# Swin block in fp32: P times v takes the twelve heads of one window, then the twelve of the other

## The edit

The loop over the two windows moves from the innermost place of the nest to the outermost. The same 24 matmuls are issued with the same operands, the same outputs and the same single semaphore increment behind the last; only their order differs. Before, successive matmuls alternate between the two halves of the array's rows, and the group of 32 output partitions changes with every second one. After, the first twelve stand in the lower half of the rows and the next twelve in the upper half, and the group of 32 output partitions changes with every one.

```diff
@@ probs_times_v
                 eng.nop(nofuse=True)
-                for c in range(CH):
-                    for r in range(4):
-                        for w in range(2):
+                for w in range(2):
+                    for c in range(CH):
+                        for r in range(4):
                             keys, dims = slice(PAD * w, PAD * w + TOK), INNER // CH * c + HEAD_DIM * r
                             last = eng.matmul(o_ps[32 * r:32 * r + 32, w, TOK * c:TOK * c + TOK],
                                               v_sb[keys, b.ring(2), p, dims:dims + HEAD_DIM],
```

## The computation

```python
def _window_attention(x, w_qkv, pos_emb, w_out, b_out):
    x = jnp.roll(x, (-disp, -disp), axis=(1, 2))
    q, k, v = jnp.split(x @ w_qkv, 3, axis=-1)
    q, k, v = (part(q), part(k), part(v))          # b, heads, windows, 49, 32
    dots = jnp.einsum('bhwid,bhwjd->bhwij', q, k) * HEAD_DIM ** (-0.5)
    dots = dots + pos_emb[rel[..., 0], rel[..., 1]]
    dots = dots.at[:, :, -nw:].add(ul)
    dots = dots.at[:, :, nw - 1::nw].add(lr)
    attn = jax.nn.softmax(dots, axis=-1)
    out = jnp.einsum('bhwij,bhwjd->bhwid', attn, v)
    ...
    out = out @ w_out + b_out
    return jnp.roll(out, (disp, disp), axis=(1, 2))

def swin_block(...):
    x = x + _window_attention(_ln(x, ln1_g, ln1_b), w_qkv, pos_emb, w_out, b_out)
    h = _ln(x, ln2_g, ln2_b)
    h = jax.nn.gelu(h @ w_mlp1 + b_mlp1) @ w_mlp2 + b_mlp2
    return x + h
```

## Where the time went without the edit

| what | value |
|---|---|
| time, median of 3 runs | 2740.3 us (2738.58 to 2741.93) |
| the profiled execution's own time | 2738.89 us |
| its span in the trace | 2737.1 us |
| mean granted TensorE clock | 0.997 of full speed |
| busy: TensorE matmul (PE) | 2700.9 us, 99% |
| busy: TensorE weight load (PEld) | 2453.3 us, 90% |
| busy: VectorE (DVE) | 2190.3 us, 80% |
| busy: GpSimd (POOL) | 2101.4 us, 77% |
| busy: ScalarE (ACT) | 1932.4 us, 71% |

### Its profile

The page is one execution under the profiler, slowest core; times in us unless marked ns, Lnnn a source line. Parts: engine busy times, 40 slices in busy tenths (PEclk is TensorE's granted clock), DMA queues, the critical chain, the costliest instruction groups (busy, mean ns, idle before and its releaser), DMA issues.

```text
span 2737.1 us, 146144 instructions
## 1 busy us (share of the span) xinstructions
PE 2700.9 (99%) x64394; PEld 2453.3 (90%) x64394; DVE 2190.3 (80%) x6028; ACT 1932.4 (71%) x4357; POOL 2101.4 (77%) x2059
## 2 busy tenths in 40 slices
PE   7999999999999999999999999999999999999997
PEld 5899999999999999999999999999999999999996
DVE  4888888888888888788878888888888888888875
ACT  3777777777777777777777777777777777777774
POOL 4777787777778777777777787778777777877774
PEclk9999999999999999999999999999999999999998
DMA  1000000000000000000000000000000000000000
GB/s 28 17 19 17 19 19 17 17 19 19 17 19 19 17 17 19 19 17 17 19 19 17 19 19 17 17 19 19 17 18 20 17 17 19 19 17 17 21 15 11
DMA packets 31706, 49.13 MB, mean 18 GB/s; under 512 B 5555, under 2 KB 30981, under 8 KB 31077
## 3 DMA queue, kind: packets, MB, share of 16 engines
q1 hardware_dynamic: 30740, 39.34, 4.9%
q10 hardware_dynamic: 336, 0.44, 0.1%
HBM read 20.51 MB, written 19.27 MB: 15 GB/s over the span
## 4 chain that ended last, share of the span: by engine, by line
PE 98%; DVE 1%; SPq 0%; ACT 0%; issue 0%; POOL 0%; DMA 0%; DVEq 0%; ACTq 0%
PE qk_ps L802 18%; PE pT_ps L913 14%; PE s_ps L899 13%; PE o_ps L931 11%; PE v_ps L802 11%; PE up_ps L880 10%; PE o_ps L944 10%; PE up_ps L802 9%; PE v_ps L852 2%; PE qk_ps L812 2%; SPq L238 0%; DMA x_in<-in_x 0%; SPq L250 0%; DVE gT L719 0%; DVE h_arg L708 0%
## 5 line engine op out<-in xcount | busy, mean ns | idle before, releaser
L376 POOL TENSOR_TENSOR s_sb<-s_sb,s_max 113x588 f32<-113x588 f32 x512 | 601.0, 1174 | 314.3 <-DVE s_max L642 297.0
L383 POOL TENSOR_TENSOR probs<-s_sb,s_rec 113x588 f32<-113x588 f32 x512 | 601.7, 1175 | 113.8 <-DVE s_rec L655 100.4
L472 ACT ACTIVATE pT<-pT_ps 113x294 f32<-113x294 f32 x1024 | 421.9, 412 | 130.3 <-PE pT_ps L913 129.8
L913 PE MATMUL pT_ps<-ident,probs 113*113 113x113 f32 x3072 | 510.1, 275 | 0.5 <-ACT pT L472 0.3
L634 DVE TENSOR_TENSOR s_sb<-s_ps,bias_sb 113x588 f32<-113x588 f32 x512 | 391.3, 764 | 138.4 <-PE s_ps L899 138.4
L913 PEld LDWEIGHTS pT_ps<-ident,probs 113*113 113x113 f32 x3072 | 414.0, 178 | 29.8 <-ACT pT L472 0.6
L899 PEld LDWEIGHTS s_ps<-k_sb,q_sb 32*49 32x49 f32 x24576 | 329.4, 121 | 91.5 <-issue 68.3
L446 ACT ACTIVATE q_sb<-qk_ps 128x400 f32<-128x400 f32 x384 | 194.7, 507 | 301.2 <-PE qk_ps L802 286.9
L648 DVE TENSOR_REDUCE s_sum<-s_sb 113x12 f32<-113x588 f32 x512 | 388.2, 758 | 20.6 <-ACT s_sb L463 20.6
L899 PE MATMUL s_ps<-k_sb,q_sb 32*49 32x49 f32 x24576 | 393.7, 207 | 0.0
L642 DVE TENSOR_REDUCE s_max<-s_sb 113x12 f32<-113x588 f32 x512 | 379.9, 742 | 0.1
(11 more groups left out here) (74 smaller groups left out, 5376.2 us busy)
## 6 DMA issues: line engine op xcount, KB each, us to landing
x_in<-in_x SPq DMA_DIRECT2D x128, 147.0 KB
out<-x SPq DMA_DIRECT2D x128, 147.0 KB
wqkv_raw<-in_w_qkv ACTq DMA_DIRECT2D x1, 432.0 KB, 5.3
w_raw<-in_w_mlp SPq DMA_DIRECT2D x2, 144.0 KB
bias_sb<-in_mask SPq DMA_DIRECT2D x1, 173.0 KB
wout_sb<-in_w_out SPq DMA_DIRECT2D x1, 144.0 KB
pos_sb<-in_pos_emb SPq DMA_DIRECT2D x7, 1.3 KB
ident<-in_identity SPq DMA_DIRECT2D x1, 64.0 KB, 2.3
```

Of the source, the lines that this page charges most:

```text
L376: eng.tensor_tensor(at, at, s_max[:, p].unsqueeze(2).broadcast_to([SPAN, HEADS, TOK]), ALU.subtract).then_inc(shifted, 1)
L383: eng.tensor_tensor(probs[:, p].rearrange("q h w j -> q (h w) j")[:, :, 0:TOK], s_sb[:, p].rearrange("q b c (w j) -> q (b c w) j", w=2), s ...
L472: eng.activation(pT[:, p % 2, CH * half:CH * half + CH].rearrange("q c h i -> q (c h) i"), pT_ps[0:SPAN, 0:CH * 128].rearrange("q (c i) -> ...
L913: last = eng.transpose(pT_ps[0:SPAN, 128 * j:128 * j + SPAN], probs[:, p, CH * half + j].rearrange("q w j -> q (w j)")[:, 0:SPAN], ident[0 ...
```

## Measured

New time over old: 1.0036, so close to no change.

The changed kernel took 2749.38 us (median of 8, 2747.72 to 2750.03), the kernel before 2739.94 us (median of 8, 2738.58 to 2741.93). The ratio is 1.0036 with a 95% interval of 1.0026 to 1.0045: slower by 0.36%, about 9.4 us.

A forecast was written before the change was run, and what follows sets the result against it. The prediction took TensorE to set the end, with changes in P times v counting 512 times. Uncovered first loads add 128 us to 2740, giving 2868, lowered to 2860 us for some cover left; range 2700 to 2960 us.

The forecast's parts named there:

- The doubt that nothing is lost: P times v: at 12.7 ns a pass, tiles of the same half must already overlap; 2740 us, chance of the same 0.23.
- TensorE sets the end: Whole kernel: 98% of the chain of waits is PE; a call's gain or loss reaches the end about one for one, 512 times.
- Uncovered weight loads: P times v: first loads of 20 of 24 matmuls uncovered behind a forerunner in their own rows; 0.25 us a call, 128 us.
- The price of a load, 12.5 ns: P times v: cost of each uncovered first load, 20 of them making 0.25 us a call.
- The second load of a matmul stays as it is: P times v: the second load meets its own matmul's first pass before and after the change, so nothing changes for it.
- A gain from four column groups in turn, 2689 us: P times v: neighbours sharing an output column group hinder each other; four groups in a row save 51 us; chance of faster 0.2.

## Afterwards

### Why the prediction had its direction by luck, and its mechanism and size wrong

**The main cause.** A matmul of this stage (49 rows, 32 stationary columns) stands on one of the eight tiles, one half of the array's rows by one group of 32 columns. Matmuls on different tiles run side by side: in the kernel before the first eight passes start 6.7 ns apart, although each lasts over 200 ns. A tile by itself takes a pass only every 42 to 47 ns: with two tiles in turn the third, fifth, seventh and ninth passes start at 68, 111, 156 or 157 and 199 ns. With the window innermost a tile comes again after eight matmuls, with the window outermost after four, and then the next pass has to wait for it: the fifth pass of the changed kernel starts at 67 ns and not at 27. With the order chunk, window, head, in which all eight tiles are used before one comes again, the kernel took 2740.44 us (the kernel before 2738.98 us beside it); with head, chunk, window, which has only two tiles in six matmuls, it took 2819.15 us; the changed kernel, with four, takes 2749.38 us. A call of P times v takes 610 ns with eight tiles in turn, 631 ns with four and 766 ns with two, and 512 times the difference (10.7 and 80 us) is about what the kernel lost (9.4 and 80.2 us). One thing the runs can't separate: in this kernel each tile also writes to a PSUM bank and a group of 32 partitions of its own, so it isn't shown whether the array's tile or that place in PSUM is what is busy.

**The forecast, 2860 us, slower with a chance of 0.57.** The kernel is slower, but by 9.4 us and not by 120, and not for the reason given. That the direction came out is luck. The doubt that nothing is lost (2740 us) lay much nearer.

**TensorE sets the end, and a change in this stage reaches it one for one.** Right. The time in this stage grew by 10.5 us in the trace, the span by 10.6 us. Even with the third chunk left out it nearly holds: the stage lost 140 us, the kernel 133 us.

**Uncovered weight loads, 20 of 24 matmuls at 12.5 ns, 128 us.** This is the step that failed, in its mechanism and its size. The prediction held that a load is uncovered when the matmul ahead of it stands in the same half of the rows. With 18 of 23 neighbours in the same half the kernel kept its time (ratio 1.0004, 0.9994 to 1.0014), and the passes of one half start 6.7 ns apart, just as passes of alternating halves do. The whole loss of the changed kernel is 20.9 ns a call, where 250 ns were forecast, and it has another cause. The weight loads too start 6.7 ns apart where neighbours differ in the column group alone (the first four with the order chunk, window, head), as they do across the halves in the kernel before.

**The price of a load, 12.5 ns.** The forecast's 0.25 us a call are 20 loads at 12.5 ns, and no run shows this term. At that price for 32 columns, the 98 columns of a load in the projection would be 38 ns; the starts there leave much less. The passes of the projection start 87 ns apart. (The 0.47 us up to the next stage divided by six are only 78 ns, as that stage starts 32 ns after the sixth pass.) In P times v and in q times k the second pass on a tile starts 41 ns after its load, for 49 moving columns in both, 0.84 ns a column. At that rate the projection's 96 columns would take 80 ns (an estimate), and about 6 of the 87 ns are left over. What the runs show of a load is its place on a tile: the second load starts 28.5 ns after the first for 32 columns in P times v and 42.5 ns for 49 in q times k, so 17 columns more are 14 ns more, 0.82 ns a column.

**The second load of a matmul stays as it is.** Right, as far as its start goes. Before and after alike, the second load on the first tile of a call (told from the first loads by its 106 ns against 103) starts 28.5 ns after the first, while the tile's first pass, 228 ns long, is under way, and the tile's second pass starts 67 or 68 ns after the first.

**The doubt that 12.7 ns a pass means overlap within one half of the rows, so nothing is lost.** This was the better argument, and it was given too little weight. It lacked only the busy time of a tile. The starts of the kernel before give it: the second pass on a tile starts 67 or 68 ns after the first, and q times k, which has four tiles in turn, starts four passes every 44 to 47 ns. Eight tiles at 6.7 ns from start to start are 53 ns, more than the 42 to 47 ns that a tile is busy; four are 27 ns, less, so the tile makes the next pass wait.

**A gain from four column groups in turn, 2689 us.** No sign of it: the order chunk, window, head changes the column group at every matmul too, and took the time of the kernel before (2740.44 us against 2738.98 us).

**Why only 21 ns.** Up to the 32nd pass the changed kernel is 56 ns behind. Behind that both kernels have a pause, with the 34th pass at 297 to 299 ns, and this takes the 56 ns in. Then matmuls come in every 16.7 ns: in the kernel before matmuls 18 to 24 take their first passes at 307, 324, 340, 357, 374, 390 and 407 ns, so with eight tiles in turn none of them is held up. With one window left there are four, and a tile is wanted again after 67 ns, while it needs 108 ns for the two passes of a matmul here: a tile whose matmul starts at 306 ns takes the next one at 414 ns, where the kernel before starts its like at 374 ns. The last pass starts at 494 instead of 472 ns. With only the last two chunks in the new order the loss was the same (2750.63 us against 2737.81 us, 631.7 ns a call), so the part behind the pause is enough for all of it. But the early part is enough for most of it too. With the new order in the first two chunks alone the kernel took 2748.67 us, 17 ns more a call, and the loss showed up behind the pause at a matmul whose own order hadn't changed. The author's reading is a queue that lets in a pass only when the one 32 places ahead has ended (the 33rd starts at 254 or 255 ns, 26 ns after the first ends at 228), and by this reading an early wait for a tile is paid late. The two losses don't add up: in the changed kernel the queue would by this reading let that matmul in at about 393 ns (an estimate, from the run with only the first 32 passes reordered), and its tile takes it only at 414 ns, so only the later one counts. The queue was read from the starts alone and not tested by a run.

### What to carry to other kernels

When small matmuls share the array as they do here, order them so that as many different tiles as possible (half of the rows with column group) come before one is used again: with eight in turn a call of P times v took 610 ns, with four 631 ns, with two 766 ns. Which of the coordinates changes fastest made no difference here (2740.44 us against 2738.98 us), the distance to the next use of a tile did. Price such a reordering from the busy time of a tile (44 to 47 ns in q times k, 42 to 47 ns here) and the distance between starts (6.7 ns in both), both read from the starts of a neighbouring stage, not from the mean time per pass (12.7 ns here). A loss in front of a pause in the same engine can vanish in it (the changed kernel is 56 ns behind at pass 32 and level at pass 34) or come back behind it (with only the first 32 passes reordered, a matmul of the old order came 19 ns late), so look at the start of each pass and not only at the length of the stage.

### What the runs showed of the hardware

- Passes on different tiles start as close as 6.7 ns, and the second pass of a matmul starts after first passes of later ones (inferred from the starts and durations: the trace doesn't name the matmul of a pass): with two tiles in turn two passes start 7 ns apart and the third at 68 ns, with four tiles and twelve matmuls of one window ahead of the other's the fifth comes at 67 ns, with eight tiles the ninth at 68 ns. With four tiles but only eight matmuls a window the other window's tiles came in at 53 ns, against 137 ns with twelve, so how far on in the program they stand counts too.
- A call of 48 passes isn't three times 16: its first 32 passes start within 201 ns, its last 16 add 273 ns. Leaving out a third of this stage took 133 us off the kernel (2738.98 to 2605.73 us), of 313 us in the stage.
- In P times v and q times k, where a matmul runs as two passes, the second load on a tile starts 28.5 ns after the first for 32 columns and 42.5 ns for 49, 14 ns more for 17 columns more, and passes of 96 columns start 87 ns apart in the projection. The matmuls of q and k, which run as one pass each, start 0.19 us apart for 400 columns, just under 0.5 ns a column.
